# Merged splits of the expert weights at other places of GpSimd's order, and spare matmuls in the heads and leads of two self-attentions

### What does this kernel compute?

```python
# the routed and the shared feed-forward part of layer 1; x is (4, 512, 128), F = 512, E = 8
...
def _mlp(x, w1, b1, w2, b2):
    h = jax.nn.gelu(jnp.einsum('bsd,di->bsi', x, w1) + b1)
    return jnp.einsum('bsi,id->bsd', h, w2) + b2
...
# the self-attention of layer 1
scores = jnp.einsum('bshd,btd->bhst', q, k) * softmax_scale[0]
attn = jax.nn.softmax(scores, axis=-1)
out = jnp.einsum('bhst,btd->bshd', attn, v).reshape(B, S, D)
```

### What was edited?

`prepare` splits both matrices of an expert in one cast and one subtraction over 128x1024 elements, from one load (the host lays w1 and w2 side by side) and with one store for a routed expert. Loads go to two staging tiles in turn and are issued one set ahead. The sets are split behind other steps: three behind the keys' projection of SELF0's batch 0, two behind each of the layer norms of batches 1 to 3, and the sets of layer 1 behind the keys' projections of batches 1 to 3 of SELF1. The biases are split by a function of their own. Spare matmuls (128 columns by 512) stand in the heads of both self-attentions (3 and 22 in the first; 60, 4 and 30 in the second), and behind each of the 22 lead matmuls one or two.

```diff
+    def warm(n):
+        put("warm", n, len(steps))
...
+    def lead(xs):
+        for i, x in enumerate(xs):
+            put(*x[0], h=x[1])
+            warm(1 + i % 2)
+
+    run(norm(SELF0, 0))
+    warm(3)
+    run(self_head(SELF0))
+    warm(22)
+    lead(self0_lead)
     run(self0)
     run(merge(cross0_lead + cross0_rest, self0_tail, 4))
     ffn(FFN0, cross0_tail)
     put("sum", 0)
+    warm(60)
     run(norm(SELF1, 0))
-    run(self_head(SELF1) + self1_lead)
+    warm(4)
+    run(self_head(SELF1))
+    warm(30)
+    lead(self1_lead)
     run(self1)
...
-        halves = nc.dram_tensor("halves", (2, E, 2, P, 2, F), F16).ap()
+        halves = nc.dram_tensor("halves", (2, E, P, 4, F), F16).ap()
...
-            PREPARE_AT = {("mT", SELF0, 6): (0, 1), ("mT", SELF0, 10): (2, 3), ("mT", SELF0, 13): (4,), ("mT", CROSS0, 2): (5,),
-                          ("mT", CROSS0, 6): (6,), ("mT", CROSS0, 10): (7,), ("mT", CROSS0, 13): (8,),
-                          ("mT", SELF1, 1): (9,), ("mT", SELF1, 2): (10, 11), ("mT", SELF1, 6): (12,),
-                          ("mT", SELF1, 10): (13, 14), ("mT", SELF1, 12): (15,), ("mT", SELF1, 14): (16, 17)}
+            PREPARE_AT = {("proj", SELF0, 0, "k"): (0, 1, 2), ("ln", SELF0, 1): (3, 4), ("ln", SELF0, 2): (5, 6),
+                          ("ln", SELF0, 3): (7, 8), ("proj", SELF1, 1, "k"): (9, 10, 11, 12),
+                          ("proj", SELF1, 2, "k"): (13, 14, 15), ("proj", SELF1, 3, "k"): (16, 17)}
+            BIAS_AT = {("ln", SELF0, 2): 0, ("proj", SELF1, 1, "k"): 1}
...
+            def load_expert(n):
+                ly, e = divmod(n, E + 1)
+                if n >= 2:
+                    pool.wait_ge(sem("halves_low"), n - 1)
+                if ly and not e:
+
+                    pool.wait_ge(sem("mx_filled"), routed_down(FFN0, TILES - 1))
+                eng.dma_start(stage(n), a["w12"][ly, e]).then_inc(sem(f"expert_loaded{n % 2}"), 16)
 
             def prepare(n):
                 ly, e = divmod(n, E + 1)
...
-                eng.tensor_copy(w1h[:, to, :], w1f[:]).then_inc(sem("halves_high"), 1)
-                eng.tensor_copy(w2h[:, to, :], w2f[:]).then_inc(sem("halves_high"), 1)
...
+                eng.tensor_copy(to[:, 0::2, :], stage(n)).then_inc(sem("halves_high"), 1)
+                pool.wait_ge(sem("halves_high"), n + 1)
+                eng.tensor_tensor(to[:, 1::2, :], stage(n), to[:, 0::2, :], ALU.subtract).then_inc(sem("halves_low"), 1)
                 if e:
-                    pool.wait_ge(sem("halves_low"), 2 * n + 2)
-                    for second, low, half in ((0, 0, w1h), (0, 1, w1l), (1, 0, w2h), (1, 1, w2l)):
-                        eng.dma_start(halves[ly, e - 1, second, :, low], half[:, to, :]).then_inc(sem("halves_stored"), 16)
+                    pool.wait_ge(sem("halves_low"), n + 1)
+                    eng.dma_start(halves[ly, e - 1], to).then_inc(sem(f"halves_stored{e % 2}"), 16)
+
+            def prepare_all(ns):
+                load_expert(ns[0])
+                for n, following in zip(ns, ns[1:] + (None,)):
+                    if following:
+                        load_expert(following)
+                    prepare(n)
...
                 elif kind == "warm":
 
-                    n, = args
-                    once("pv_read", ons_before(("pv", SELF1, 0, 0)))
+                    n, step = args
+                    read = sum(k in ("ou", "ypv") for k, _, _ in steps[:step])
+                    if read:
+                        once("pv_read", read)
+                    once("const16_loaded", 16)
                     for _ in range(n):
-                        mm(pv[:], c16("id16"), xh[:, 0], start=True, stop=True)
+                        mm(pv[:], c16("id16"), const16[:, 0:S], start=True, stop=True)
```

More of the change, by code:

```diff
@@ L44 @@
 NSUM = 3
+LAST_BEFORE_BIAS = (5, 9)
 ROW0 = D + E
@@ L318, in ffn @@
                 put("bsum", k, h=1)
-                put("warm", 4)
+                warm(4)
                 put("passed", k)
             put("choose", h=1)
-            put("warm", 9)
+            warm(9)
             for x in ("a", "b", "c", "d"):
                 put("place" + x, h=1)
-                put("warm", 4)
+                warm(4)
             lists = [("list", c) for c in range(CHUNKS)]
@@ L328, in ffn @@
                 put(*x, h=1)
-                put("warm", 8)
+                warm(8)
             lists = lists[AHEAD // CHUNK:]
@@ L366, in plan @@
     cross1_steps, cross1_tail = cross1()
-    run(norm(SELF0, 0) + self_head(SELF0) + self0_lead)
+    def lead(xs):
[7 more added lines that the diff above has]
+    lead(self0_lead)
     run(self0)
@@ L526, in build @@
         kB = kzf[:, nk:2 * nk].rearrange("p (h b c) -> p h b c", h=H1, b=B)
[L527 to L532, removed]
+        stage0 = sb("stage0", [P, 2, F])
+        wsplit = sb("wsplit", [P, 2, 4, F], F16)
+        w1h, w1l, w2h, w2l = (wsplit[:, :, k, :] for k in range(4))
         b1 = sb("b1", [P, 2, E + 1, FT])
@@ L539, in build, with stage, spare_split @@
         on_words = on[:].rearrange("p a g s -> p (a g s)")
+        def stage(n):
+            first = n // (E + 1) * 4 * S
+            return on_words[:, first:first + 2 * S].rearrange("p (k f) -> p k f", k=2) if n % 2 else stage0[:]
+        def spare_split(ly):
+            return on_words[:, ly * 4 * S + 2 * S:ly * 4 * S + 4 * S].bitcast(F16).rearrange("p (k f) -> p k f", k=4)
         def hidden_part(unit, low):
@@ L617, in build @@
         in_tile = cf[:, 0:2 * CHUNK * P // 2].bitcast(F16).rearrange("p (k n r) -> p k n r", k=2, n=CHUNK)
-        after = sb("after", [P, CHUNK, P], F16)
+        after = ont[:, 1, 0:CHUNK, 0:P // 2].bitcast(F16)
         within = ont[:, 0]
@@ L630, in routed_weights @@
             k = linear(ph, i) % NW
-            part = (w1f, w2f)[second][:].bitcast(F16) if k == 2 else words_w[second][:, 2 * F * k:2 * F * (k + 1)]
+            part = stage0[:, second, :].bitcast(F16) if k == 2 else words_w[second][:, 2 * F * k:2 * F * (k + 1)]
             return part.rearrange("p (v f) -> p v f", v=2)
@@ L853, in load_routed_first @@
                 sp.dma_start(routed_weights(0, ph, i),
-                             halves[LAYER[ph], bass.ds(expert_reg[ph, i], 1), 0].rearrange("o p v f -> (o p) v f"))\
+                             halves[LAYER[ph], bass.ds(expert_reg[ph, i], 1), :, 0:2].rearrange("o p v f -> (o p) v f"))\
                     .then_inc(sem(f"first_loaded{slot_no}"), 16)
@@ L859, in load_routed_second @@
                 sp.dma_start(routed_weights(1, ph, i),
-                             halves[LAYER[ph], bass.ds(expert_reg[ph, i], 1), 1].rearrange("o p v f -> (o p) v f"))\
+                             halves[LAYER[ph], bass.ds(expert_reg[ph, i], 1), :, 2:4].rearrange("o p v f -> (o p) v f"))\
                     .then_inc(sem(f"second_loaded{slot_no}"), 16)
@@ L925, in _ @@
                         sp.wait_ge(sem("st_filled"), at["sc", CROSS0, B * G - 1, 0, J - 1]["st"] + 1)
-                    sp.wait_ge(sem("halves_stored"), 16 * 4 * E * (LAYER[ph] + 1))
+                    for k in range(2):
+                        sp.wait_ge(sem(f"halves_stored{k}"), 16 * E // 2 * (LAYER[ph] + 1))
                     sp.wait_ge(sem("experts_known"), LAYER[ph] + 1)
@@ new lines, in _, with split_bias @@
+            BIAS_AT = {("ln", SELF0, 2): 0, ("proj", SELF1, 1, "k"): 1}
+            def split_bias(ly):
+                pool.wait_ge(sem("halves_low"), LAST_BEFORE_BIAS[ly])
+                if ly:
+                    pool.wait_ge(sem("mx_filled"), routed_down(FFN0, TILES - 1))
+                both = stage0[0:40, 0, :]
+                eng.dma_start(both, a["b1r"][ly]).then_inc(sem("b1_loaded"), 16)
+                pool.wait_ge(sem("b1_loaded"), 16 * (ly + 1))
+                pool.wait_ge(sem("rstd_ready"), finished["ln"])
+                pool.wait_ge(sem("cl_ready"), finished["proj"])
+                high = stage0[:, 1, :].bitcast(F16)[:, 0:F]
+                eng.tensor_copy(b1r[0:E, :], stage0[0:E, 0, :]).then_inc(sem("bias_split"), 1)
+                eng.tensor_copy(high[32:32 + E, :], stage0[32:32 + E, 0, :]).then_inc(sem("bias_split"), 1)
+                pool.wait_ge(sem("bias_split"), 3 * ly + 2)
+                eng.tensor_tensor(b1r[32:32 + E, :], stage0[32:32 + E, 0, :], high[32:32 + E, :], ALU.subtract)\
+                   .then_inc(sem("bias_split"), 1)
+                pool.wait_ge(sem("bias_split"), 3 * ly + 3)
@@ L983, in prepare @@
+            def load_expert(n):
[3 more added lines that the diff above has]
+                if ly and not e:
+                    pool.wait_ge(sem("mx_filled"), routed_down(FFN0, TILES - 1))
+                eng.dma_start(stage(n), a["w12"][ly, e]).then_inc(sem(f"expert_loaded{n % 2}"), 16)
             def prepare(n):
                 ly, e = divmod(n, E + 1)
-                to = 1 - ly if e else ly
-                if n:
-                    pool.wait_ge(sem("halves_low"), 2 * n)
```

(43 more changed lines are left out.)

### What does the profiler show before the change?

One profiled execution on the slowest core, in us unless ns is written; L12 is line 12 of the kernel. 1 busy time (PEld: TensorE's weight loads), 2 busy tenths in 40 slices (PEclk: granted clock), 3 DMA queues, 4 the chain that ended last, 5 costly groups with the idle time before them and its releaser, 6 DMA issues.

```text
span 1171.9 us, 23386 instructions
## 1 busy us (share of the span) xinstructions
PE 940.6 (80%) x7557; PEld 489.6 (42%) x7557; DVE 754.2 (64%) x1982; ACT 625.1 (53%) x1174; POOL 410.5 (35%) x452
## 2 busy tenths in 40 slices
PE   3988888888898978887752988998888998839882
PEld 1222222222455545477640222222224777529871
DVE  3787778873534467877522887879836565585554
ACT  1365666757545661066641487767774443615551
POOL 6100441441333231378872153314430000017772
PEclk8597779879989989999985598979989999859997
DMA  6020212310212100388865031103110000027875
GB/s 217 1 97 8 94 64 83 138 37 15 82 63 83 58 10 1 90 219 224 221 136 157 19 101 50 55 22 103 58 56 1 1 10 19 10 63 226 277 240 182
DMA packets 80232, 105.24 MB, mean 90 GB/s; under 512 B 12118, under 2 KB 52599, under 8 KB 79540
## 3 DMA queue, kind: packets, MB, share of 16 engines
q1 hardware_dynamic: 64676, 75.45, 20.5%
q0 software_dynamic: 15440, 28.29, 9.4%
HBM read 75.79 MB, written 28.44 MB: 89 GB/s over the span
## 4 chain that ended last, share of the span: by engine, by line
PE 41%; DVE 14%; issue 9%; DMA 8%; POOL 6%; ACT 4%; SPq 1%; POOLq 0%; DVEq 0%; ACTq 0%
PE pv L1465 6%; PE mx L1411 5%; DMA sums<-rope,target 3%; PE small L1441 3%; DVE mneg L1818 2%; PE small L1339 2%; PE small L1341 2%; PE small L1340 2%; POOL sums L1120 1%; DMA w2f<-in_w 1%; PE small L1500 1%; PE small L1472 1%; PE mx L1560 1%; PE mx L1339 1%; POOL on L1025 1%
## 5 line engine op out<-in xcount | busy, mean ns | idle before, releaser
L1213 ACT ACTIVATE pt<-small 128x512 f32<-128x512 f32 (+1 forms) x608 | 330.9, 599 | 198.3 <-PE small L1441 118.6
L1818 DVE TENSOR_REDUCE mneg<-mx 128x1 f16<-128x512 f32 x512 | 320.9, 684 | 94.1 <-PE mx L1411 92.4
L1411 PE MATMUL mx<-ks,qs 32*128 32x512 f16 x512 | 145.1, 442 | 55.2 <-DVE mneg L1818 33.7
L1465 PE MATMUL pv<-pt,va 128*32 128x512 f32 x1024 | 160.7, 704 | 2.6 <-ACT pt L1213 2.3
L1040 POOL TENSOR_TENSOR rstd<-veps,minus_half 128x4 f32<-128x4 f32 x24 | 25.0, 1044 | 336.0 <-DVE veps L1764 336.0
L1441 PE MATMUL small<-qm,ks 32*128 32x512 f16 x512 | 133.7, 425 | 7.1 <-ACT pt L1213 7.1
L1411 PEld LDWEIGHTS mx<-ks,qs 32*128 32x128 f16 x512 | 33.0, 93 | 247.2 <-issue 222.9
L1025 POOL DMA_INDIRECT on<-tokens,source x78 | 79.3, 1017 | 85.5 <-DVE source L1988 33.0
L1055 POOL TENSOR_TENSOR cl<-cf,ch 128x512 f16<-128x512 f32 (+1 forms) x21 | 23.9, 1137 | 158.6 <-ACT ch L1136 158.6
L1652 PE MATMUL small<-of_expert,b1r 128*128 128x128 f16 x312 | 70.5, 226 | 3.5 <-issue 1.8
L1289 ACT ACTIVATE va<-small 128x512 f32<-128x512 f32 x78 | 46.5, 596 | 49.6 <-PE small L1341 47.7
(11 more groups left out here) (359 smaller groups left out, 2298.5 us busy)
## 6 DMA issues: line engine op xcount, KB each, us to landing
ks<-halves SPq DMA_DIRECT2D x52, 256.0 KB
qs<-halves SPq DMA_DIRECT2D x52, 256.0 KB
w1f<-halves SPq DMA_DIRECT2D x26, 256.0 KB
w2f<-halves SPq DMA_DIRECT2D x26, 256.0 KB
qs<-planes SPq DMA_DIRECT2D x48, 128.0 KB, 2.2
planes<-ch SPq DMA_DIRECT2D x40, 128.0 KB, 2.3
w1f<-in_w POOLq DMA_DIRECT2D x18, 256.0 KB, 2.9
w2f<-in_w POOLq DMA_DIRECT2D x18, 256.0 KB, 3.1
```

The source lines that it names most:

```text
L1213: eng.activation(pt[0:rows, t % NPT, :], small[0:rows, score_bank[u], :], ACT.Exp, scale=scale)\
L1411: mm(mx[:, u % NMX, :], qs[r, slot_of[ph, n], tile(qt)], ks[r, ks_slot[ph, n], :], start=True, stop=True)\
L1465: last = mm(out, vals, pt[:, t, :], start=kt == 0, stop=kt == QT - 1)
L1818: eng.tensor_reduce(mneg[:, n % 2, qt, r:r + 1], mx[:, u % NMX, :], AX.X, ALU.max, negate=True)\
```

### What were the times without the change?

| | before |
|---|---|
| median of three runs | 1165.35 us |
| lowest and highest | 1162.29, 1178.3 us |
| profiled execution, its own time | 1174.06 us |
| span of its trace | 1171.9 us |
| mean granted TensorE clock | 0.871 |
| busy: TensorE, VectorE, ScalarE, GpSimd | 940.6, 754.2, 625.1, 410.5 us |

### What happened to the run time?

The kernel now needs 4.5% more time.

| | before | after |
|---|---|---|
| median | 1168.55 us (4 runs) | 1226.5 us (4 runs, 1213.32 to 1234.47) |
| ratio to before | 1 | 1.0451, 95% interval 1.0319 to 1.0582 |
| span of the profiled execution | 1171.9 us | 1221.2 us |
| mean granted TensorE clock | 0.871 | 0.865 |
| busy: TensorE, GpSimd | 940.6, 410.5 us | 1005.5, 370.4 us |

The change made the kernel slower by 4.5%. GpSimd works 40 us less, as it was meant to; TensorE works 65 us more.

What follows compares the result with a forecast made beforehand. TensorE was taken to bound both self-attention stretches, with VectorE the next limit. The terms 11.4 - 3 + 5 + 3 = 16 us gave 1149 us, faster by 1.4%, with a range of 1127 to 1166 us.

Steps and rivals of the forecast that it cites:

- the way to the other side: Counter-case: spare matmuls outlasting the second head's wait and a hold behind four sets together exceed the gain; about 1190 us.
- 11.4 us: Both self-attention streams: starting at the higher clock, they shrink to about VectorE's busy time, bringing 6.3 + 5.1 us.
- 3 us for a slow begin of the leads: Leads of both layers: if the clock has fallen again, spare matmuls run slowly and delay them; 3 us off.
- 5 us for a layer norm that no longer waits: Layer norm held up by an old split place, rstd at 254.17 us: moving the split brings about 5 us.
- 3 us for the rest: GpSimd elsewhere: mostly idle, so the rest of the splits' saving is off the path; given 3 us.
- a risk of some 10 us: Second self-attention: four sets split at one place hold up the next addition and layer norm by some 10 us.
- The prediction's other risk: Second self-attention's head: the 60 spare matmuls run at the lower clock beyond the 19.07 us wait.

### Why was the prediction wrong?

It forecast 1149 us, from 1165 us, and the kernel took 1226.5 us against 1168.55 us; in the profiled executions the difference is 49.3 us. Two causes of about equal size made it slower, and both were named only as the way to the other side, or at a fraction of their size.

**The spare matmuls in the leads are the first cause.** The prediction held that they and those of the heads would let the stream behind each lead begin at 2.4 GHz, shrink two stretches of 29 us to VectorE's busy time and so bring 11.4 us, less 3 us for a slow begin of the leads. Two steps of that failed. First, the leads did not run at the higher clock: for 20 us a busy TensorE did not bring it. The windows view of the changed kernel's first lead (window, length, busy us of TensorE, its weight loads, VectorE, ScalarE and GpSimd, granted clock, DMA) has TensorE busy for 10.00 of 10.00 us at a granted clock of 0.50, that is at 1.2 GHz, twice over:

```profile
25.00:35.00 10.00, 10.00 (x21) 1.71 (x20) 5.47 (x9) 0.00 (x0) 6.35 (x8) 0.50 0.48 154
35.00:45.00 10.00, 10.00 (x20) 1.61 (x19) 5.46 (x8) 0.00 (x0) 6.80 (x6) 0.50 0.45 160
```

The Trainium skill's page "TensorE: Matmul & The Clock Gate" says in its section "What's actually happening" that the default state is throttled "and activity releases the throttle"; by that the leads should soon have run at 2.4 GHz. These two rows do not agree, and the measurement decides: in this lead the clock rose only at about 52 us (a lead matmul takes 0.60 us at 50.98 us and 0.38 us at 52.42 us).

Second, the stream did begin at the higher clock but did not keep it. Its score matmuls took 0.38 us at 53.29 us; then TensorE waited 1.41 us for VectorE, and at 57.85 us eight value products took 1.93 us, as before the change (1.94 us). In layer 1 the higher clock lasted from 675.20 us to about 677 us. Nothing that shows was left of the 11.4 us: with the spare matmuls alone layer 0 took 0.1 us less behind its lead than before, and layer 1's stream 4.4 us more.

The price was the larger error: 3 us were booked for both leads, and 26.8 us were measured. At 1.2 GHz a lead step costs TensorE 1.29 us on average with its one or two spare matmuls, where VectorE needed 0.60 us. So TensorE became the limit of both leads: each layer's norm behind its lead came 14.0 and 12.8 us later, 26.8 us of the 49.3 us. With the spare matmuls alone the kernel took 1208.39 us (1.031 of before); without those of the leads alone, 1191.82 us (1.016 of before, against 1.045 of the whole change); with the same number in the leads but a quarter of the columns, on the old splits, 1184.38 us (1.008).

**The new places of layer 1's splits are the second cause.** The prediction gave the splits 5 us for a layer norm that no longer waits, and 3 us for the rest, as work off the path. The first term was right in mechanism and size: from the same step to the same step around that norm TensorE took 7.52 us before and 2.84 us after, 4.7 us less. The second term failed, by its sign: work off the path became work on it in layer 1, whose stream took 26.1 us longer. In layer 1, four sets stand ahead of an addition, and three ahead of a layer norm; GpSimd takes its steps in the program's order, and TensorE waited 5.20 and 10.37 us behind the two; its longest such wait there was 1.4 us before the change. The prediction had that hold as a risk of some 10 us, outside its sum. The merged splits without any spare matmul took 1199.37 us (1.024 of before); with layer 1's sets put back to their old places, still merged, 1158.88 us (0.983 of before). The move back saves 27 us in layer 1: 15.0 us of TensorE's waits for VectorE (30.6 to 15.6 us) and 11.5 us because its matmuls then run at a mean granted clock of 0.88 and not 0.82. That the clock is lower because of the holds is argued, not shown.

In layer 0, behind the first lead, the merged splits alone gained 20.9 us; the prediction had the 5 us, and 3 us for all the rest. 14.1 us of them are the same 3741 matmuls in less busy time (479.73 and 465.63 us, mean granted clock 0.88 and 0.91); why the clock was higher is not shown. In the whole change only 7.1 us of this gain were left; why is open too.

**The head's 60 spare matmuls were harmless.** They ended at the higher clock, 13.11 us long, 8.78 us before TensorE was needed. The prediction's other risk, that they run past the wait, did not come. Nor is a gain shown: the kernels with and without the heads' spare matmuls, both without those of the leads, took 1.016 and 1.024 of before, with overlapping intervals, and from the norm before the second head to the one behind its lead 40.37 and 40.33 us.

What stays open is why the clock stayed at 0.50 for most of the leads, what raised it at their end, and what would have kept it in the streams.

### What carries over to other kernels?

Price filler work at the lower clock, and against the engine that sets the pace there: filler in a true wait cost nothing here, filler between instructions that another engine paces did, once it outlasted that engine. Do not book a higher clock as a gain before a trace of the filler shows it, and shows how long it lasts. When work of an in-order engine is moved, look up which instruction stands next behind the new place and who waits for it; the same merged splits gave 2.4% of loss or 1.7% of gain by the places of one layer alone.

### What did the runs show of the hardware that was not expected?

TensorE without a gap stayed at 1.2 GHz for 20 us: from 25 to 45 us it was busy for all of the time at 0.50, in the changed kernel and, at 0.51 and 0.50, with the spare matmuls alone. In the changed kernel the ten microseconds behind that were granted 0.64: the clock rose at about 52 us (score matmuls of 0.38 us at 53.29 us) and was low again behind a wait of 1.41 us (0.58 us at 56.92 us). In the first lead it had fallen some 1 us behind a wait of 4.21 us. In layer 1's stream it fell at about 677 us without a wait that the timeline names.

At that clock, a lead matmul that reads 32 rows and the spare one of 128 rows behind it start 0.53 us apart (26.55 and 27.08 us). In one run of spare matmuls they start closer: behind the pair at 28.15 us the next lead matmul comes at 29.12 us, so if its change of shape takes 0.53 us again, the two of the pair start 0.44 us apart. With spare matmuls of 128 columns the leads still grew by 5 us each.
